# A four-layer transformer kernel on eight cores: fewer normalisations, scales moved into masks and rounding, one-pass reciprocals, another order

## The chip, the cores and the metric

The kernel runs on all eight cores of one Trainium2 chip. Each core holds 4 of the 32 sequences and computes on its own; there is no traffic between cores. The metric is the device time of one execution in microseconds, that of the slowest core. TensorE is the matmul engine (PE in the profile), VectorE is DVE, ScalarE is ACT, GpSimd is POOL and SyncE, which issues nearly all transfers, is SP.

## The reference

`x` is (32, 128, 256) in float32, `ctx` has the same shape. Four residual layers follow each other, each on a normalised input and gated by a tanh:

```
def norm(x): return (x - mean(x)) / sqrt(var(x) + 1e-5)
x = x + tanh(g_xattn[0]) * cross_attention(norm(x), ctx)          # 16 heads of 16
x = x + tanh(g_ffn[0])   * ragged_attention(norm(x))              # 8 heads of 32
x = x + tanh(g_xattn[1]) * norm(x) * decayed_sums(ctx * ctx)      # r = 0.9 r + ctx*ctx
x = x + tanh(g_ffn[1])   * relative_and_experts(norm(x))
```

`ragged_attention(s)` normalises its input again, `xn = norm(s) * w + b`. The 128 tokens are four slices of 32; slice e uses only the first 256 / 2^e channels of `xn` for queries, keys and values, and the same number of output channels; then `s` is added. `relative_and_experts(s)` normalises again too, runs attention of 16 heads with a relative position term, adds `s` to get `src`, normalises a third time, `x2`, and adds 32 experts of width 128, of which a sigmoid router keeps the best 4 per token:

```
h = relu(einsum('bsd,edh->bseh', x2, keys))
src + einsum('bseh,ehd,bse->bsd', h, values, gate)
```

So the ragged layer has two normalisations of the same rows in sequence, and the relative layer, whose input is the sum behind the decayed layer, has two as well (of that sum, and of the result).

## The kernel before

One core works through 12 steps, (layer, sequence) for the layers cross, ragged and relative and 4 sequences each; the decayed layer is folded into the start of the relative steps. A sequence is one tile of 128 tokens by 256 channels. Ahead of a step stand its normalisations, in parts (`norms`): VectorE takes the statistics (`stats`: one `bn_stats`, one `bn_aggr`), GpSimd makes 1/sqrt(var + eps) (`invert`: an addition and a power, each of one column), VectorE applies it (`apply`). A cross step has one such round, a ragged step two (x to t, then t to `xn`, with `x += tanh(g) * t` in between for the residual), a relative step three ahead of `xn` (for the decayed layer; x to `aux`; `aux` to `xn`) and one behind the layer.

`xn` is transposed by TensorE, copied by ScalarE into `xnT` (in ragged steps with zeros where slices have no channels), and projected to keys and queries (`proj_T`: 8 matmuls of 128x128x128 in float32, 16 records in the profile). Cross and ragged queries are then put on the rows of their heads by VectorE (`place`, with the masks `own` and `own_bias`); relative ones are split in two float16 parts and picked by 0/1 matrices (`set_picks`, `pick_terms`). Units of four heads follow: scores, a maximum on VectorE, exponentials on ScalarE, transposition, a copy, the product with the values. Then `inverses` takes the reciprocals of a step's 16 (ragged: 8) sums and spreads them over 256 columns; TensorE transposes these, and `norm_heads` multiplies.

The experts' weights arrive in 16 chunks of two experts, a key and a value part each, in four stage buffers. Each part is scaled by a power of two on GpSimd (`scale_chunk`, L661), rounded to float16 on ScalarE (`split_high`, L1033) and the rest is taken on GpSimd (`split_low`, L668). The experts run in two groups of two sequences, 16 pairs of experts each: `hidden` (L898), `hidden_high` on ScalarE, `hidden_low` on VectorE, `outputs` (L919), and `add_outputs` on VectorE (L1279). Each product takes three float16 passes. The second group needs the last relative step; the first group only the second one.

The scales of the queries (`QK_SCALE`) are multiplied into the weights: VectorE does it for the cross layer, GpSimd for the others (L691).

The order of each engine's instructions is fixed at build time. `timetable` holds a stage for every piece of work with its engine, a cost in nanoseconds and its inputs, and lays them out greedily by urgency: the remaining way to the end plus `HASTE` of the step and `STAGE_HASTE` of the kind of stage. The engines then issue in that order and wait on semaphores, so the table's costs set an order and no time.

Of the kernel before, what the change touches and what calls it, by code (L numbers as in the profile page):

```python
# [20 lines left out]
ALU = mybir.AluOpType  # L21
# [114 lines left out]
def last_in_bank(bank, k, *i):  # L136
# [4 lines left out]
HASTE = [-6000, 0, 2000, 1000, -6000, 0, 6000, -6000, 3000, 1000, 2000, 4000]  # L141

EXPERTS = ("hidden", "hid_high", "hid_low", "outputs", "added")
WEIGHTS = ("stage", "scale", "split_high", "split_low", "fetch", "scale_wq")

STAGE_HASTE = dict(added=-1000, choose=-42000, constants=-43000, copy_v=-47000, decayed=54000, decayed_copy=63000, expert_T=18000, expert_copy=40000, expert_low=9000,
                   fetch=14000, heads=6000, hid_high=-35000, high=-7000, input_copy=1000, inverse_T=3000, inverse_copy=6000, inverses=6000, logits=-16000, low=-16000,
                   max=1000, norm=2000, out=-1000, pick=27000, pick_copy=-35000, place=5000, pos_high=26000, pos_load=32000, pos_low=19000, pos_store=83000,
                   positions=28000, rel=1000, rel_copy=1000, rel_load=8000, rel_store=18000, router_exp=54000, rstd=67000, scale=-59000, scale_queries=49000,
                   scale_wq=-85000, select=-2000, shift=-20000, source=-99000, split_high=-67000, split_low=-59000, square=119000, stage=-64000, tanh=-30000,  # L150
                   transpose=3000, unselect=11000, update=-1000, v=-9000, zero=-38000)
PATIENCE, IDLE = 100, 43
# [13 lines left out]
def arrival(stage):  # L166

    name, n, u = stage
    if name == "fetch":
        return list(FETCHES.values())[n][0]  # L170
    if name == "stage":
        return STAGE_START
    return {"norm": 3400 if n == 0 else 11000, "scale_queries": 7200, "qk": 8200 if n == 0 else 12500, "tanh": 7600, "v": 15000, "copy_v": 18500}.get(name, 0)


def timetable():
# [31 lines left out]
    add("dve", "scale_queries", 0, 0, 1050, [])  # L208
# [3 lines left out]
    for n in range(STEPS):  # L212
# [3 lines left out]
        for part in range(layer + 2):  # L216
            first = [("update", before(n), 0)] + ([("decayed_copy", b, 0)] if rel else []) if part == 0 else [("rstd", n, part - 1)]
            if part == layer + 1:
                first += [("input_T", n - 2, 0), ("norm", n - 1, kind(n - 1) + 1)]
            ns = {(0, 0): 550, (0, 1): 320, (1, 0): 550, (1, 1): 1400, (1, 2): 320, (2, 0): 1170, (2, 1): 1080, (2, 2): 1000, (2, 3): 320}[layer, part]  # L220
            add("dve", "norm", n, part, ns, first)
            if part <= layer:
                add("pool", "rstd", n, part, 1100 if rel and part == 0 else 890, [("norm", n, part)])
        ready = ("norm", n, layer + 1)
        if not rel:
            add("pool", "bias", n, 0, 700, [ready, ("constants", 0, 0)])
# [4 lines left out]
        add("pe", "qk", n, 0, 1970 if layer == CROSS else 1790, [("input_copy", n, 0), ("scale_queries", 0, 0), ("scale_wq", layer, 0)], takes=3)  # L231
# [7 lines left out]
        else:  # L239
            add("dve", "place", n, 0, 1115, [("qk", n, 0), ("scale_queries", 0, 0), ("scores", n - 2, units(n - 2) - 1)], frees=3)  # L240
# [37 lines left out]
        add("dve", "update", n, 0, (400, 800, 1410)[layer], [("out", n, 0), ("bias", n, 0), ("constants", 0, 0)], frees=shared)  # L278
# [112 lines left out]
def norm_index(i, n):  # L391

    return sum(kind(j) >= min(i, RELATIVE) for j in range(n + 1))
# [25 lines left out]
def build(nc, a, out):  # L419
    with ExitStack() as ctx:  # L420
# [25 lines left out]
        m["key_scale"], m["val_scale"] = sb("key_scale", [P, 1]), sb("val_scale", [P, 1])  # L446
# [10 lines left out]
        var, rstd = sb("var", [P, B, 4]), sb("rstd", [P, B, 4])  # L457
# [64 lines left out]
        consts_set, tanh_done, scaled, bq_scaled, wq_scaled = sem("consts_set"), sem("tanh_done"), sem("consts_scaled"), sem("bq_scaled"), [sem(f"{layer}_wq_scaled") for layer in LAYERS]  # L522
# [4 lines left out]
        t0_ready, products_ready, src_ready, xn_ready, bias_added = sem("t0_ready"), sem("products_ready"), sem("src_ready"), sem("xn_ready"), sem("bias_added")  # L527
# [23 lines left out]
        with nc.Block() as block:  # L551
# [71 lines left out]
            def _(pool):  # L623
                nc.gpsimd.memset(m["eps"][:], EPS).then_inc(consts_set, 1)
                nc.gpsimd.memset(m["minushalf"][:], -0.5).then_inc(consts_set, 1)
                nc.gpsimd.memset(m["key_scale"][:], KEY_SCALE).then_inc(consts_set, 1)
                nc.gpsimd.memset(m["val_scale"][:], VAL_SCALE).then_inc(consts_set, 1)

                nc.gpsimd.memset(v[:], 0.0).then_inc(v_zeroed, 1)
                pool.wait_ge(consts_set, 4)  # L630

                def invert(i, n):
# [3 lines left out]
                    gates = sum(kind(j) == RELATIVE for j in range(n)) if i == 0 else 0  # L636
# [62 lines left out]
            def _(pe):  # L699
# [27 lines left out]
                def queries_keys(n):  # L727
# [5 lines left out]
                    if batch(n) == 0:  # L733
                        pe.wait_ge(wq_scaled[kind(n)], 1)
# [612 lines left out]
```

## Time and profile before

| | us |
|---|---|
| median of 3 runs | 273.88 |
| lowest, highest run | 273.26, 287.96 |
| profiled execution | 275.6 |
| its span, slowest core (core 4) | 273.8 |
| spans of all cores | 266.5 to 273.8 |
| median span of cores 0 to 3, 4 to 7 | 268.5, 272.9 |
| granted TensorE clock, cores 0 to 3, 4 to 7 | 0.984, 0.978 of full |

The profile is of one execution, on the core that took longest. Its span runs from the first to the last instruction; the time of the execution is 1.8 us longer. TensorE's durations overlap, since matmuls are pipelined: the row of a matmul of 256 columns reads 0.27 us, while one starts every 0.11. A row's "idle before" names what ended the wait.

### The profile page before, as it was taken

Reading aid. Unit: us, or ns where it says so; the run is one execution under the profiler, and the core shown is the slowest. Engines: PE = TensorE matmul, PEld = TensorE weight load, DVE = VectorE, ACT = ScalarE, POOL = GpSimd, SP = SyncE. Lnnn points to the kernel's source line nnn. Section 1 sums busy time; section 2 is a strip of 40 time slices with the busy share of each in tenths; the row PEclk is TensorE's granted clock in tenths of the full one; section 3 lists DMA queues with packets and bytes.
Section 4 is the critical chain, followed back from the end, with each engine's and each line's share of the span. In section 5 each row is a group of like instructions: output and inputs, shape, how many; then the busy total and the mean of one; then the engine's idle time right before and its main releaser. Section 6 shows DMA issues by size and latency. Waiting matters only on the chain.

```text
span 273.8 us, 6188 instructions; the slowest of 8 cores (266.5 to 273.8 us)
## 1 busy us (share of the span) xinstructions
PE 238.3 (87%) x2008; PEld 184.5 (67%) x2008; DVE 212.2 (78%) x562; ACT 153.1 (56%) x535; POOL 109.9 (40%) x156
## 2 busy tenths in 40 slices
PE   0578999997979867979869879999999999999993
PEld 0556876775767656645545746778787789888882
DVE  1267558788898986878876556897998999988886
ACT  2055569797648737779988587572641151221210
POOL 4037699999988996797620010000000200000000
PEclk9999999999989989999995699999999999999999
DMA  7999656530513222576664055544000001000001
GB/s 121 298 241 280 206 116 178 145 79 23 134 43 114 73 82 78 160 218 206 156 219 152 12 192 147 168 151 143 12 2 4 0 2 41 0 0 4 2 0 38
DMA packets 29214, 29.01 MB, mean 106 GB/s; under 512 B 2176, under 2 KB 25984, under 8 KB 29056
## 3 DMA queue, kind: packets, MB, share of 16 engines
q1 hardware_dynamic: 28752, 28.55, 36.4%
q8 instruction: 17, 0.28, 0.4%
q14 instruction: 13, 0.11, 0.2%
q10 hardware_dynamic: 432, 0.08, 0.1%
HBM read 19.18 MB, written 9.44 MB: 105 GB/s over the span
## 4 chain that ended last, share of the span: by engine, by line
PE 46%; DVE 17%; issue 10%; ACT 10%; POOL 8%; DMA 6%; DVEq 0%; SPq 0%; ACTq 0%
PE bank L898 12%; PE bank L919 11%; PE bank L724 7%; ACT probs L1001 5%; PE bank L806 3%; DVE t L1279 3%; PE bank L824 3%; DMA ctxT<-in_ctxT 3%; DMA rel_shifted<-rel_scratch 2%; POOL keys_lo L668 2%; PE bank L836 2%; DVE q_own L1266 2%; DVE probsT L1208 1%; POOL vals_staged L661 1%; DMA rel_scratch<-rel_rows 1%
## 5 line engine op out<-in xcount | busy, mean ns | idle before, releaser
L1279 DVE SCALAR_TENSOR_TENSOR t<-bank,gate,t 128x256 f32<-128x256 f32 x124 | 52.5, 476 | 4.8 <-PE bank L919 4.6
L1053 ACT ACTIVATE q_own<-bank 128x512 f16<-128x512 f32 x32 | 19.0, 595 | 54.7 <-PE bank L919 33.4
L919 PE MATMUL bank<-vals_hi,q_own 128*128 128x256 f16 x256 | 47.7, 273 | 0.4 <-DVE q_own L1266 0.3
L638 POOL TENSOR_TENSOR var<-mean_var,eps 128x1 f32<-128x1 f32 x28 | 6.7, 238 | 97.4 <-DVE mean_var L1098 97.2
L1001 ACT ACTIVATE probs<-bank,neg_max 128x128 f32<-128x128 f32 x96 | 33.7, 364 | 19.5 <-DVE neg_max L1202 18.5
L919 PE MATMUL bank<-vals_lo,q_own 128*128 128x256 f16 x128 | 34.9, 273 | 0.0
L824 PE MATMUL bank<-shape_constants,probs 128*128 128x128 f32 x160 | 26.4, 290 | 4.3 <-DVE probsT L1208 2.3
L1001 ACT ACTIVATE probs<-rel_shifted,neg_max 128x128 f32<-128x128 f32 x64 | 24.8, 393 | 6.4 <-DVE neg_max L1197 6.4
L919 PEld LDWEIGHTS bank<-vals_hi,q_own 128*128 128x128 f16 x256 | 25.1, 98 | 4.0 <-DVE q_own L1266 0.6
L898 PE MATMUL bank<-x2T_hi,keys_hi 128*128 128x256 f16 x128 | 24.4, 272 | 1.3 <-DVE q_own L1266 1.3
L824 PEld LDWEIGHTS bank<-shape_constants,probs 128*128 128x128 f32 x160 | 19.0, 148 | 9.6 <-issue 4.3
L1208 DVE COPY probsT<-bank 128x512 f32<-128x512 f32 x28 | 19.1, 683 | 7.4 <-PE bank L824 6.5
L898 PE MATMUL bank<-x2T_hi,keys_lo 128*128 128x256 f16 x128 | 24.4, 273 | 0.0
L898 PE MATMUL bank<-x2T_lo,keys_hi 128*128 128x256 f16 x128 | 24.4, 272 | 0.0
L1266 DVE SCALAR_TENSOR_TENSOR q_own<-bank,q_own 128x512 f16<-128x512 f32 x32 | 21.9, 683 | 2.4 <-ACT q_own L1053 2.2
L1202 DVE TENSOR_REDUCE neg_max<-bank 128x4 f32<-128x512 f32 x24 | 16.4, 687 | 9.2 <-PE bank L806 8.9
L806 PE MATMUL bank<-k_all,q_own 32*128 32x128 f32 (+1 forms) x192 | 17.0, 326 | 3.7 <-DVE k_all L1176 3.7
L836 PE MATMUL bank<-probsT,v 128*32 128x128 f32 x320 | 20.0, 285 | 0.3 <-DVE probsT L1208 0.2
L1001 ACT ACTIVATION_READ_ACCUMULATOR probs<-bank,neg_max 128x1 f32 x96 | 19.5, 203 | 0.0
L806 PEld LDWEIGHTS bank<-k_all,q_own 32*128 32x128 f32 (+1 forms) x192 | 12.6, 209 | 8.8 <-issue 6.2
L640 POOL TENSOR_TENSOR rstd<-var,minushalf 128x1 f32<-128x1 f32 x28 | 15.9, 568 | 2.2
L668 POOL TENSOR_TENSOR keys_lo<-keys_staged,keys_hi 128x512 f16<-128x512 f32 x12 | 14.4, 1203 | 2.1 <-ACT keys_hi L1033 2.1
(142 smaller groups left out, 532.1 us busy)
## 6 DMA issues: line engine op xcount, KB each, us to landing
rel_scratch<-rel_rows SPq DMA_DIRECT2D x8, 512.0 KB, 4.0
rel_shifted<-rel_scratch SPq DMA_DIRECT2D x16, 256.0 KB, 3.9
rel_scratch<-cross_weights SPq DMA_DIRECT2D x8, 512.0 KB, 4.0
keys_staged<-in_keys SPq DMA_DIRECT2D x24, 128.0 KB, 3.0
vals_staged<-in_values SPq DMA_DIRECT2D x12, 256.0 KB, 4.2
cross_weights<-in_cross_weights SPq DMA_DIRECT2D x2, 512.0 KB, 8.4
ragged_weights<-in_ragged_weights SPq DMA_DIRECT2D x1, 1024.0 KB, 15.4
relative_weights<-in_relative_weights SPq DMA_DIRECT2D x2, 512.0 KB, 6.4
```

The source lines that it names most:

```text
L668: nc.gpsimd.tensor_tensor(lo, scaled_w, hi, ALU.subtract).then_inc(lo_split, 1)
L724: ins = nc.tensor.matmul(ps[:, t, :], w[:, k, t * P:(t + 1) * P], src[:, k, :], start=(k == 0), stop=(k == KT - 1))
L806: ins = nc.tensor.matmul(score_part(k, i), q_own[rows, n % 2, p, t, :], k_all[rows, n % 2, t, :], start=True, stop=True)
L824: ins = nc.tensor.transpose(banks[pT_bank(k)][:, i * S:(i + 1) * S], pr[:, k % 2, i, :], m["ident"])
L836: ins = nc.tensor.matmul(psY[32 * r:32 * r + 32, t, :], v[:, b, side, t * P + 32 * r:t * P + 32 * r + 32], prT[:, k % 2, i, :], start=(sid ...
L898: ins = nc.tensor.matmul(banks[hidden_bank(q)][:, j * width:(j + 1) * width], keys[kp][:, k, CHUNK * c + j, :], x2p[xp][:, k, group * widt ...
L919: ins = nc.tensor.matmul(banks[bank][:, t * D:(t + 1) * D], hT[q % 2][hp][:, j * width + t * P:j * width + (t + 1) * P], vals[vp][:, e, :] ...
L1001: ins = nc.scalar.activation(pr[:, k % 2, i, :], own_scores, ACT.Exp, bias=nmax[:, k % 2, i:i + 1], accum_out=sums[:, b, h:h + 1])
L1053: nc.scalar.activation(hT[q % 2][0][:], banks[hidden_bank(q)], ACT.Relu).then_inc(h_hi, 1)
L1208: nc.vector.tensor_copy(prT[:, k % 2], banks[pT_bank(k)].rearrange("p (h s) -> p h s", h=4)).then_inc(pT_copied_dve, 1)
L1266: nc.vector.scalar_tensor_tensor(hT[q % 2][1][:], banks[hidden_bank(q)], 0.0, hT[q % 2][0][:], ALU.max, ALU.subtract).then_inc(h_ready, 1)
L1279: nc.vector.scalar_tensor_tensor(acc[:, b], part, own, acc[:, b], ALU.mult, ALU.add).then_inc(y_added, 1)
```

## The change

Nine edits, in the words of the code:

- Ragged steps: the second normalisation is not computed from rows but from the first one's variance v. One `invert` gives two results side by side, (v + eps)^-0.5 and (v (1 + eps) + eps^2)^-0.5, by one power over two columns; the second one makes `xn` straight from x. The residual becomes `x = x * (1 + k) - mean * k` with k = tanh(g) / sqrt(v + eps), whose rows GpSimd writes to `keep`; VectorE applies them in a part of its own behind `xn`.
- Relative steps: `xn` likewise comes straight from x and the second statistics; `aux` is still made, behind `xn`.
- `scale_queries` and `scale_wq` are gone. The scales are in the masks `own` (`own_masks`) and in the picking matrices (`set_picks`, on queries only).
- Expert weights: ScalarE rounds straight from the stage buffer with the power of two as its scale; GpSimd scales the same buffer in place behind that, now with `tensor_scalar` and a constant instead of `tensor_tensor` and a broadcast column; then it takes the rest.
- `inverses`: one reciprocal that reads the sums broadcast to 256 columns.
- Ragged projections: matmuls of the second half of the channels run over the first 32 tokens only.
- `HASTE`, `STAGE_HASTE` and `IDLE` have new values, and the table new costs and inputs for what changed, so all engines' orders are other ones.

```diff
-            add("pool", "scale", c, i, 1000, [("stage", c, 0)])
-            add("act", "split_high", c, i, 530, [("scale", c, i)])
-            add("pool", "split_low", c, i, 1120, [("split_high", c, i)])
-    for later in (RAGGED, RELATIVE):
-        add("pool", "scale_wq", later, 0, 1500, [fetched("ragged" if later == RAGGED else "relative_qk")])
+            add("act", "split_high", c, i, 530, [("stage", c, 0)])
+            add("pool", "scale", c, i, 800, [("split_high", c, i)])
+            add("pool", "split_low", c, i, 1170, [("scale", c, i)])
...
-        add("pe", "qk", n, 0, 1970 if layer == CROSS else 1790, [("input_copy", n, 0), ("scale_queries", 0, 0), ("scale_wq", layer, 0)], takes=3)
+        add("pe", "qk", n, 0, (1970, 1300, 1790)[layer], [("input_copy", n, 0), *([fetched("ragged")] if n == step(RAGGED, 0) else [fetched("relative_qk")] if n == step(RELATIVE, 0) else [])], takes=3)
...
+                    twice = i == 0 and kind(n) == RAGGED or i == 1
+                    own, turn = (mv[:, b, i, 1:2], padded[i])
                     pool.wait_ge(var_ready[i], count)
-                    nc.gpsimd.tensor_tensor(var[:, b, i:i + 1], mv[:, b, i, 1:2], m["eps"][:], ALU.add).then_inc(var_padded[i], 1)
-                    pool.wait_ge(var_padded[i], count + gates)
-                    ins = nc.gpsimd.tensor_tensor(rstd[:, b, i:i + 1], var[:, b, i:i + 1], m["minushalf"][:], ALU.pow)
+                    nc.gpsimd.tensor_tensor(var[:, b, i:i + 1], own, m["eps"][:], ALU.add).then_inc(var_padded[i], 1)
+                    turn += 1
+                    if twice:
+                        nc.gpsimd.tensor_scalar(var[:, b, i + 1:i + 2], own, 1.0 + EPS, EPS * EPS, ALU.mult, ALU.add).then_inc(var_padded[i], 1)
+                        turn += 1
+                    pool.wait_ge(var_padded[i], turn)
+                    last = i + 2 if twice else i + 1
+                    ins = nc.gpsimd.tensor_tensor(rstd[:, b, i:last], var[:, b, i:last], m["minushalf"][:].to_broadcast([P, last - i]), ALU.pow)
...
+                    if kind(n) == RAGGED:
+                        pool.wait_ge(rstd_ready[i], count)
+                        nc.gpsimd.tensor_tensor(keep[:, b, 0:1], rstd[:, b, 0:1], m["tg"][:, 2:3], ALU.mult).then_inc(var_padded[i], 1)
+                        turn += 1
+                        pool.wait_ge(var_padded[i], turn)
+                        nc.gpsimd.tensor_scalar(keep[:, b, 1:2], mv[:, b, 0, 0:1], keep[:, b, 0:1], -1.0, ALU.mult, ALU.mult).then_inc(keep_ready, 1)
+                        nc.gpsimd.tensor_scalar(keep[:, b, 2:3], keep[:, b, 0:1], 1.0, None, ALU.add).then_inc(keep_ready, 1)
...
-                    pool.wait_ge(staged[i], 16 * (KT + 1) * (c // STAGES + 1))
-                    w, power = (vst[i].rearrange("p c d -> p (c d)"), m["val_scale"]) if part else (kst[i].rearrange("p k c h -> p (k c h)"), m["key_scale"])
-                    nc.gpsimd.tensor_tensor(w, w, power[:].to_broadcast([P, CHUNK * D]), ALU.mult).then_inc(weights_scaled, 1)
+                    pool.wait_ge(hi_split, 2 * c + part + 1)
+                    w, power = (vst[i].rearrange("p c d -> p (c d)"), VAL_SCALE) if part else (kst[i].rearrange("p k c h -> p (k c h)"), KEY_SCALE)
+                    nc.gpsimd.tensor_scalar(w, w, power, None, ALU.mult).then_inc(weights_scaled, 1)
...
-                    for t in range(KT):
-                        for k in range(KT):
-                            ins = nc.tensor.matmul(ps[:, t, :], w[:, k, t * P:(t + 1) * P], src[:, k, :], start=(k == 0), stop=(k == KT - 1))
+                    for t in range(KT):
+                        for k in range(KT):
+                            seen = wide if k else S
+                            ins = nc.tensor.matmul(ps[:, t, 0:seen], w[:, k, t * P:(t + 1) * P], src[:, k, 0:seen], start=(k == 0), stop=(k == KT - 1), skip_group_check=wide < S)
...
-                        apply(0, n, tb, xb).then_inc(t0_ready, 1)
-                        dve.wait_ge(t0_ready, batch(n) + 1)
-                        stats(1, tb, b)
-
-                        chain.link(nc.vector.scalar_tensor_tensor(xb, tb, m["tg"][:, 2:3], xb, ALU.mult, ALU.add))
...
-                        apply(1, n, xn[:, n % 2], tb).then_inc(xn_ready, 1)
...
+                    elif kind(n) == RAGGED:
+                        dve.wait_ge(keep_ready, 2 * batch(n) + 2)
+                        nc.vector.tensor_scalar(xb, xb, keep[:, b, 2:3], keep[:, b, 1:2], ALU.mult, ALU.add).then_inc(residual_ready, 1)
...
-                        apply(1, n, ab, xb).then_inc(src_ready, 1)
-                        dve.wait_ge(src_ready, b + 1)
-                        stats(2, ab, b)
...
-                    chain.link(nc.vector.reciprocal(rec[:, b, 0:heads], sums[:, b, 0:heads]))
-                    nc.vector.tensor_copy(y[:, b].rearrange("p (h d) -> p h d", h=heads),
-                                          rec[:, b, 0:heads].unsqueeze(2).to_broadcast([P, heads, D // heads])).then_inc(inv_ready, 1)
+                    nc.vector.reciprocal(y[:, b].rearrange("p (h d) -> p h d", h=heads), sums[:, b, 0:heads].unsqueeze(2).to_broadcast([P, heads, D // heads])).then_inc(inv_ready, 1)
```

In the table the inverses' cost stays at 450 ns. The other parts of the diff are the semaphores for the above.

## Rows read from the trace of the kernel before

**Rows 1.** The page: busy time, share and instructions of each engine.

```profile
PE 238.3 (87%) x2008; PEld 184.5 (67%) x2008; DVE 212.2 (78%) x562; ACT 153.1 (56%) x535; POOL 109.9 (40%) x156
```

**Rows 2.** Windows: stretch, its length, each engine's busy us (count), PEclk, DMA, GB/s.

```profile
20.00:60.00 40.00, 38.52 (x344) 29.28 (x343) 28.23 (x69) 29.07 (x125) 34.46 (x42) 1.00 0.63 174
60.00:140.00 80.00, 68.00 (x557) 49.13 (x552) 66.40 (x179) 60.85 (x219) 66.71 (x90) 0.96 0.42 120
140.00:166.00 26.00, 21.64 (x145) 13.91 (x144) 15.70 (x45) 19.63 (x65) 1.77 (x4) 0.80 0.38 131
166.00:225.00 59.00, 56.84 (x525) 45.32 (x524) 52.60 (x130) 28.20 (x90) 1.78 (x4) 1.00 0.23 69
225.00:267.00 42.00, 41.90 (x385) 37.58 (x386) 37.30 (x99) 9.50 (x19) 0.00 (x0) 1.00 0.02 8
```

**Rows 3.** Line 898, experts: duration ns min/median/max, first and last start.

```profile
L898 PE MATMUL bank<-x2T_hi,keys_hi x128: 269/272/283, 166.5 to 265.3; 128*128 128x256 f16 x128
```

**Rows 4.** Timeline of TensorE, matmuls (PE) and weight loads (PEld): start, us, what.

```profile
60.17 1.86 PEld L724 LDWEIGHTS bank<-xnT,ragged_weights 128*128 128x128 f32 x16 [0.20 <-issue]
...
79.52 3.39 PE L724 MATMUL bank<-xnT,ragged_weights 128*128 128x128 f32 x16
...
151.13 3.75 PE L724 MATMUL bank<-xnT,relative_weights 128*128 128x128 f32 x16 [0.28 <-ACT xnT L952]
...
224.83 0.52 PEld L879 LDWEIGHTS bank<-selw,xnT 128*128 128x128 f32 x4 [0.30 <-issue]
```

**Rows 5.** Instructions by line and form, VectorE's normalisations: busy us, mean ns, idle before.

```profile
L1098 DVE BATCH_NORM_AGGREGATE mean_var<-bn_stats 128x2 f32<-128x6 f32 x28 | 5.0, 177 | 1.2
L1130 DVE SCALAR_TENSOR_TENSOR x_all<-t,tanh_gates,x_all 128x256 f32<-128x256 f32 x4 | 2.6, 662 | 0.0
L1106 DVE TENSOR_SCALAR t<-x_all,mean_var,rstd 128x256 f32<-128x256 f32 x4 | 2.5, 636 | 0.8 <-POOL rstd L640 0.8
L1096 DVE BATCH_NORM_STATS2 bn_stats<-t 128x6 f32<-128x256 f32 x4 | 1.7, 422 | 0.2
```

**Rows 6.** Timeline of VectorE at the first relative step.

```profile
92.85 0.18 DVE L1098 BATCH_NORM_AGGREGATE mean_var<-bn_stats 128x2 f32<-128x6 f32 x1
...
98.43 0.40 DVE L1106 TENSOR_SCALAR xn<-aux_all,mean_var,rstd 128x256 f32<-128x256 f32 x1
```

**Rows 7.** Timeline of GpSimd at the same place.

```profile
93.59 0.60 POOL L640 TENSOR_TENSOR rstd<-var,minushalf 128x1 f32<-128x1 f32 x1
...
96.59 0.63 POOL L640 TENSOR_TENSOR rstd<-var,minushalf 128x1 f32<-128x1 f32 x1
```

**Rows 8.** Timeline of TensorE, with idle time before a row and its releaser.

```profile
78.87 0.71 PE L806 MATMUL bank<-k_all,q_own 64*128 64x128 f32 x8 [1.53 <-DVE k_all L1176]
...
98.89 0.44 PE L718 MATMUL bank<-shape_constants,xn 128*128 128x128 f32 x2 [1.40 <-DVE xn L1106]
```

**Rows 9.** By line and form: reciprocals of three sizes and the copy, VectorE.

```profile
L1214 DVE COPY y<-rec 128x256 f32<-128x256 f32 x12 | 6.5, 543 | 0.4
L1213 DVE RECIPROCAL rec<-sums 128x16 f32<-128x16 f32 x8 | 2.0, 244 | 1.7 <-ACT probs L1001 1.7
L1255 DVE RECIPROCAL sel<-sel 128x32 f32<-128x32 f32 x4 | 1.4, 353 | 0.1
L1213 DVE RECIPROCAL rec<-sums 128x8 f32<-128x8 f32 x4 | 0.8, 190 | 0.0
```

**Rows 10.** By line and form: GpSimd's power, variance, scaling, memset and constant multiplication.

```profile
L640 POOL TENSOR_TENSOR rstd<-var,minushalf 128x1 f32<-128x1 f32 x28 | 15.9, 568 | 2.2
L661 POOL TENSOR_TENSOR keys_staged<-keys_staged,key_scale 128x512 f32<-128x512 f32 x12 | 12.7, 1062 | 0.1
L638 POOL TENSOR_TENSOR var<-mean_var,eps 128x1 f32<-128x1 f32 x28 | 6.7, 238 | 97.4 <-DVE mean_var L1098 97.2
L629 POOL MEMSET v<- 128x2048 f32 x1 | 1.8, 1804 | 0.0
L691 POOL TENSOR_SCALAR ragged_weights<-ragged_weights 128x512 f32<-128x512 f32 x1 | 1.5, 1497 | 0.1
```

More of the change, by code:

```diff
@@ L214, in timetable @@
         rel, shared = layer == RELATIVE, shared_bank(n)
[L216 to L220, printed above, removed]
+        stats_parts, own = (1, 1, 2)[layer], (1, 1, 2)[layer]
+        for part in range((2, 3, 4)[layer]):
+            first = [("update", before(n), 0)] + ([("decayed_copy", b, 0)] if rel else []) if part == 0 else [("rstd", n, min(part, stats_parts) - 1)]
+            if part == own:
+                first += [("input_T", n - 2, 0), ("norm", n - 1, (1, 1, 2)[kind(n - 1)])]
+            ns = {(0, 0): 550, (0, 1): 320, (1, 0): 550, (1, 1): 320, (1, 2): 400, (2, 0): 1170, (2, 1): 1080, (2, 2): 320, (2, 3): 320}[layer, part]
             add("dve", "norm", n, part, ns, first)
-            if part <= layer:
-                add("pool", "rstd", n, part, 1100 if rel and part == 0 else 890, [("norm", n, part)])
-        ready = ("norm", n, layer + 1)
+            if part < stats_parts:
+                add("pool", "rstd", n, part, (890, 1700, 1100 if part == 0 else 1150)[layer], [("norm", n, part)])
+        ready, kept = ("norm", n, own), ("norm", n, (1, 2, 3)[layer])
         if not rel:
-            add("pool", "bias", n, 0, 700, [ready, ("constants", 0, 0)])
+            add("pool", "bias", n, 0, 700, [kept, ("constants", 0, 0)])
         if layer == RAGGED:
@@ L277, in timetable @@
         add("pe", "out", n, 0, 870 if rel else 1050, [("heads", n, 0)], takes=shared)
-        add("dve", "update", n, 0, (400, 800, 1410)[layer], [("out", n, 0), ("bias", n, 0), ("constants", 0, 0)], frees=shared)
+        add("dve", "update", n, 0, (400, 800, 1410)[layer], [("out", n, 0), kept, ("bias", n, 0), ("constants", 0, 0)], frees=shared)
         if rel:
@@ L391, in norm_index @@
 def norm_index(i, n):
-    return sum(kind(j) >= min(i, RELATIVE) for j in range(n + 1))
+    return sum(i == 0 or kind(j) == RELATIVE for j in range(n + 1))
 def wait(eng, sem, value):
@@ L732, in queries_keys @@
                         pe.wait_ge(w_loaded[CROSS], 16)
-                    if batch(n) == 0:
-                        pe.wait_ge(wq_scaled[kind(n)], 1)
+                    if n == step(RAGGED, 0):
+                        pe.wait_ge(w_loaded[RAGGED], 16)
+                    if n == step(RELATIVE, 0):
+                        pe.wait_ge(relative_loaded[0], 16)
                     take(3, "qk" if kind(n) == RELATIVE else "placed")
@@ L972, in set_picks @@
                             for other in range(2):
-                                ins = nc.scalar.activation(own_terms[:, :, :, other, part] if i else own_terms[:, :, :, part, other], one, ACT.Copy)
+                                ins = nc.scalar.activation(own_terms[:, :, :, other, part] if i else own_terms[:, :, :, part, other], one, ACT.Copy, scale=1.0 if i else QK_SCALE[RELATIVE])
                             ins.then_inc(picks_set, 1)
@@ L1077, in scale_queries @@
                     dve.wait_ge(own_ready, 4)
-                    dve.wait_ge(bq_scaled, 2)
+                    for layer in (CROSS, RAGGED):
+                        nc.vector.tensor_scalar(own[:, layer], own[:, layer], QK_SCALE[layer], None, ALU.mult).then_inc(own_ready, 1)
+                    dve.wait_ge(own_ready, 6)
+                    dve.wait_ge(small_loaded, 32)
                     for layer in (CROSS, RAGGED):
@@ L1169, in place @@
                     if n == 0:
[L1170 removed]
+                        dve.wait_ge(own_ready, 8)
                     if n >= 2:
```

101 lines of the change are left out of this document (46 added, 55 removed).

## The prediction, made before the changed kernel was run

> **What bounds the kernel now.** I read the page's busy times first, then the windows table, then the instructions by line and form, and last the timeline of the place where the layers change. TensorE is busy for 238.3 of 273.8 us, VectorE 212.2, GpSimd 109.9 [rows 1]. The windows show stages with different limits [rows 2]. From 225 to 267 us TensorE is busy 41.90 of 42: the experts' matmuls alone, and nothing on another engine matters. From 166 to 225 it is busy 56.84 of 59. The first expert matmul starts at 166.5 and the last ones at about 266 [rows 3], so the tail holds about 100 us that no part of this diff shortens. Ahead of it TensorE idles 1.5 us between 20 and 60, 12.0 between 60 and 140 and 4.4 between 140 and 166: 17.9 us, the most that any better flow can win, apart from what the clock costs. In 60 to 140 VectorE is busy 66.4 of 80 and GpSimd 66.7 of 80, both in an order fixed at build time, so an instruction that waits there holds everything behind it. That stage decides.
>
> **Change, part by part.**
>
> *Narrower projections.* In the ragged step the matmuls of the second input half see 32 columns instead of 128. The order's table grants this 490 ns a step. Sixteen weight loads of a full ragged projection take 1.86 us, a spacing of 0.11 us. Four loads of the router product, whose moving side has only 32 columns, take 0.52 us: 0.19 for one and 0.11 for each further one [rows 4]. The spacing is the same with a quarter of the columns, so the load sets it. I take 0. If the spacing did follow the columns, 8 of 16 records would save three quarters of 0.11 us: 0.66 us a step, 2.6 us in all; that is the other bound.
>
> *One normalisation for two.* Ragged steps lose the pass to t (2.5 us for four), its statistics (1.7 and 0.7) and the gated addition to x (2.6) [rows 5], 7.5 us together, and gain one two-scalar pass over x, of the kind of the pass to t: 2.5. The relative steps lose the statistics over aux, 2.4. VectorE is relieved of 7.4 us, all before 166. The scaling of the cross queries on VectorE is one short instruction beside the first loads and counts nothing. The latency matters more. At the first relative step the statistics end at 93.03 (92.85 + 0.18) and xn starts at 98.43: between them stand a pass to aux, statistics and a second inversion on GpSimd, in both queues' order [rows 6, 7]. With one inversion GpSimd needs 0.2 + 0.24 + 0.6 us and about 0.3 of handing over, so xn can start at 94.4, 4.0 us earlier. TensorE's wait charged to it is 1.40 us; one of 1.53 us in the ragged stage is charged to a VectorE result that stands behind such chains [rows 8]. Bounds: 1.4 us and the 12.0 us of idle time in 60 to 140. I take -4.0: one entry to the relative layer, which lies ahead of every expert matmul. What is late next is not on VectorE alone: the scratch stores and loads of the relative scores still follow.
>
> *Reciprocals over 256 columns.* Now 12 short reciprocals (0.244 us at 16 columns, 0.190 at 8) and 12 copies at 0.543 us make 0.77 us a step. With 32 columns a reciprocal takes 0.353 us, so one more column costs (0.353 - 0.190)/24 = 6.8 ns, and 256 columns cost 0.353 + 224 x 6.8 ns = 1.88 us [rows 9]. That is +1.1 us a step, +13.2 us for 12, of which ten, +11, lie before 166. The other end: if it ran as one plain pass it would cost the copy's 0.543, and save 0.23 a step. I take 1.88, since three sizes lie on one line. With the relief of 7.4, VectorE has 3.6 us more to do before 166, while it idles 13.6 us in 60 to 140; the inversions also stand between the last exponentials and the head products of their own batch, while other batches fill TensorE. On the path I take +2.0; bounds 0 and 11. The Trainium skill (VectorE: DVE Perf Modes, First, the fixed hardware budget) says that a reciprocal runs as an iterative divide with a repeat count of 8. By its 0.96 GHz that makes an estimated 2.1 us for 256 columns, so 12 of them would add 16 us rather than 13; the rows' slope agrees with the direction, at 6.8 ns rather than 8.3.
>
> *GpSimd.* The 32 scalings by a broadcast tensor (1.06 us each) become tensor-by-constant instructions and move behind ScalarE's high part, which now starts as soon as the DMA lands; ScalarE's cost is unchanged, since the factor rides on its scale. The two constant multiplications now in the trace, on the same 128x512 f32, take 1.49 us each, longer than the two-tensor form. The low end is a quarter of the 1.80 us memset of 2048 columns, 0.45 us [rows 10]. The order's table says 800 ns for it, and said 1500 for the two that were measured at 1.49. I take 1.49, the same operation and size: 32 x 0.43 = +13.8 us. The two query scalings go: -3.0. Eight inversions of 0.24 + 0.57 go: -6.5. New are about 20 one-column instructions (the second variance in 8 inversions, three kept rows in 4 ragged steps) at 0.24: +4.8. The two-column power is taken at the one-column price. Net +9.1 us, of GpSimd's 18.8 us idle between 20 and 140. From 140 to 166 GpSimd is busy for 1.77 us only [rows 2], so the weights were split 26 us before the first expert and their lateness alone costs nothing; inversions queued behind them do. I take +1.0; with the low end GpSimd would be 24 us lighter, with the table's 0.8 us 13 lighter. Memory traffic and SP's queue keep their transfers; a stage buffer is released at the same low part as before.
>
> *Order and clock.* The order cannot be costed by rows; it is taken at 0. But three projections of 16 matmuls ran at the lower clock, the first at 79.52 with 3.39 us and the last at 151.13 with 3.75, where a full-clock one is done in some 2 us [rows 4]; the granted clock is 0.96 of full in 60 to 140 and 0.80 in 140 to 166 [rows 2]. They follow stretches with idle TensorE, and cost some 4.5 us together. With shorter waits I take -1.0; bounds -4.5 and +1.5, one more such projection.
>
> Sum: 0 - 4.0 + 2.0 + 1.0 - 1.0 = -2.0 us against the profiled execution's own 275.6 us (span 273.8 and 1.8 around it). The median shown is 273.88, 1.7 below that execution, so -2.0 gives 271.9.
>
> **Rivals.**
>
> *Light scalings, tighter order: faster.* The constant multiplication costs 0.8 us or less in the flat form, GpSimd loses 13 us or more instead of gaining 9, and the inversions come on time. For it: the table distinguishes 800 from 1500. Against it: two rows at 1.49. Then the entries to the ragged and the relative layer gain their full 2.9 and 4.0 us, the clock gives back 3.0, the reciprocals still cost 2.0: -7.9, about 266. The same side is reached without it if the new order fills half of the 17.9 us of idle TensorE. Together 0.36. The Trainium skill (GPSIMD Engine Reference, Elementwise, side-by-side cycle accounting) gives 769 ns for 512 elements in the best one-pass loop; by it the scalings would be 9 us lighter in all than now, not 14 heavier. The trace disagrees so far, at 1.49 us.
>
> *Reciprocals on the path: slower.* Each delays its batch by 1.1 us and every VectorE instruction behind it. If the new order leaves no other work ready, ten of them cost 11 us, less 4.0 for the folds: +7, about 281. It decides when more than some seven of the ten are waited for by TensorE. For it: VectorE is 83% busy in 60 to 140, and the table still prices the step at 450 ns, so the order is laid out for work that is 1.4 us shorter than it would be. Against it: four batches are interleaved. 0.14.
>
> *GpSimd runs behind its order: slower.* At 1.49 us against a planned 0.8, the 32 scalings put it up to 22 us behind plan by the last of them; what its idle time does not absorb delays the inversions. Of 9.1 us net some 8 would reach the entry, less 2: +6, about 280. It decides when GpSimd has no gap before an inversion in the ragged stage. 0.10.
>
> *Hidden change.* The tail starts no earlier because the relative scores' transfers and exponentials set its start, and all gains ahead are idle time elsewhere: 0, 273.9. This is within 2% and counted with the forecast: 0.40.
>
> **Numbers.** About 2% is what a measurement of this kernel can tell from no change. Faster by over 2% (under 268.4) has 0.36, within 2% 0.40, slower (over 279.4) 0.24. The forecast's own range is 268 to 278. The range for 8 in 10 reaches to the fast rival with its bound on idle time half used, and to the slow ones: 262.5 to 280.5.
>
> **What would show it.** A reciprocal row near 1.88 us and x12; a POOL tensor-scalar row of 128x512, x32, near 1.49 against 0.8; the same 0.11 us spacing in ragged projections; xn of the first relative step 3 to 4 us sooner after its statistics; the first expert matmul at about 164.5 instead of 166.5, and the 100 us behind it unchanged. The prediction fails if the start of the experts moves by more than 4 us either way, or if the stretch behind it changes length because relative work left over for it is packed otherwise.

## The result: 9% slower, and the profile after

| | before | after |
|---|---|---|
| median | 273.57 us | 299.07 us |
| ratio to before, 95% interval | | 1.0917 (1.0877 to 1.0957) |
| profiled execution's span, slowest core | 273.8 | 298.7 |
| first expert matmul, start | 166.5 | 188.8 |
| last row of the same group, start | 265.3 | 291.2 |

The page of the changed kernel: busy time of each engine, then its shares of the chain that ended last.

```profile
PE 249.0 (83%) x2008; PEld 189.6 (63%) x2008; DVE 214.9 (72%) x513; ACT 154.5 (52%) x535; POOL 120.2 (40%) x156
...
PE 42%; POOL 30%; DVE 11%; issue 8%; ACT 5%; DMA 3%; DVEq 0%; SPq 0%; ACTq 0%
```

One of the four runs before was in the chip's slower state (287.96 us in the table ahead of the prediction), and the ratio leaves such runs out. GpSimd's total is 10.3 us up against [rows 1], close to the forecast 9.1. Its share of the span is 40% as before. Yet 30% of the chain that ended last now runs through GpSimd, where it was 8% before. The average tells nothing here; the place does.

The windows, cut at the first expert matmul. Columns as in [rows 2]; behind the length, the pairs of busy time and count are TensorE, its weight loads, VectorE, ScalarE and GpSimd.

```profile
20.00:60.00 40.00, 36.17 (x296) 28.10 (x294) 23.62 (x47) 27.33 (x113) 29.02 (x34) 0.93 0.64 187
60.00:140.00 80.00, 64.29 (x479) 48.66 (x480) 55.58 (x125) 49.37 (x185) 71.53 (x88) 0.83 0.28 73
140.00:188.00 48.00, 38.99 (x271) 23.17 (x270) 32.31 (x77) 35.47 (x119) 13.48 (x18) 0.82 0.48 153
188.00:246.00 58.00, 54.98 (x491) 41.96 (x490) 51.37 (x119) 25.54 (x83) 1.77 (x4) 0.97 0.23 70
246.00:292.00 46.00, 45.79 (x418) 40.70 (x417) 41.34 (x108) 12.32 (x26) 0.00 (x0) 1.00 0.02 7
```

```profile
L913 PE MATMUL bank<-x2T_hi,keys_hi x128: 269/273/421, 188.8 to 291.2; 128*128 128x256 f16 x128
```

The second fence is line 913, the experts' first product, which was line 898 in [rows 3]. The experts start 22.3 us later. From their first to their last row it was 98.8 us and is 102.4, so 3.6 us more come in the tail. From 60 to 140 us GpSimd is the busiest engine (71.5 of 80), while VectorE fell from 66.4 to 55.6 and TensorE from 68.0 to 64.3. VectorE is not loaded, it waits. The granted clock in that stretch fell from 0.96 to 0.83: TensorE, which idled for 15.7 us of the 80 (12.0 before), ran part of what it had at its lower level, 1.2 GHz.

The instructions by line and form that the change made or re-made:

```profile
L1216 DVE RECIPROCAL y<-sums 128x256 f32<-128x256 f32 x12 | 20.9, 1743 | 0.6 <-ACT probs L1016 0.5
L677 POOL TENSOR_SCALAR vals_staged<-vals_staged 128x512 f32<-128x512 f32 x12 | 18.3, 1528 | 0.0
L677 POOL TENSOR_SCALAR keys_staged<-keys_staged 128x512 f32<-128x512 f32 x12 | 18.2, 1515 | 4.9 <-ACT keys_hi L1048 4.0
L677 POOL TENSOR_SCALAR ctx_squares<-ctx_squares 128x512 f32<-128x512 f32 x8 | 12.0, 1502 | 0.3
L1116 DVE TENSOR_SCALAR xn<-x_all,mean_var,rstd 128x256 f32<-128x256 f32 x12 | 7.0, 586 | 12.2 <-POOL rstd L642 12.2
L1143 DVE SCALAR_TENSOR_TENSOR x_all<-t,rstd,x_all 128x256 f32<-128x256 f32 x4 | 3.9, 972 | 5.1 <-POOL rstd L647 5.1
L642 POOL TENSOR_TENSOR rstd<-var,minushalf 128x2 f32<-128x2 f32 x8 | 5.7, 716 | 0.7
```

A multiplication by a constant takes 1.51 us on GpSimd where the two-input form takes 1.06 [rows 10], and where the order's table has 0.8. The reciprocal of 256 columns takes 1.743 us against 0.77 for the two steps. The xn passes wait 12.2 us in all for GpSimd's power, and the passes that apply the decayed layer (line 1143) another 5.1.

The first place where it breaks, and the longest single wait, is the first ragged step. First GpSimd, then VectorE, both from the changed kernel's timeline.

```profile
35.41 1.50 POOL L677 TENSOR_SCALAR keys_staged<-keys_staged 128x512 f32<-128x512 f32 x1 [3.95 <-ACT keys_hi L1048]
36.99 1.16 POOL L684 TENSOR_TENSOR keys_lo<-keys_staged,keys_hi 128x512 f16<-128x512 f32 x1
...
54.64 1.49 POOL L677 TENSOR_SCALAR ctx_squares<-ctx_squares 128x512 f32<-128x512 f32 x1
56.21 1.15 POOL L684 TENSOR_TENSOR vals_lo<-ctx_squares,vals_hi 128x512 f16<-128x512 f32 x1
...
58.37 0.73 POOL L642 TENSOR_TENSOR rstd<-var,minushalf 128x2 f32<-128x2 f32 x1
```

```profile
51.54 0.18 DVE L1111 BATCH_NORM_AGGREGATE mean_var<-bn_stats 128x2 f32<-128x6 f32 x1
...
59.20 0.41 DVE L1116 TENSOR_SCALAR xn<-x_all,mean_var,rstd 128x256 f32<-128x256 f32 x1 [5.97 <-POOL rstd L642]
```

Eight scalings and eight subtractions stand in one row from 35.41 to 57.4, with no gap. The statistics are ready at 51.72, and the power that turns them into a scale starts at 58.37, because its place is behind the sixteen (and behind two short memsets). At the table's 0.8 us the eight scalings would be 8 x 0.7 = 5.6 us shorter and the row would end at 51.8: just when the statistics come. The order fits its price, and the price is wrong. The row also begins late: GpSimd idled 3.95 us ahead of it for ScalarE's rounding, and the first scaling starts at 35.41, where in the kernel before, with the scaling ahead of the rounding, it starts at 29.07. VectorE then stands still for 5.97 us in front of xn, and what is queued behind xn on it stands with it. TensorE's next idle row shows who waits at the end of that line, a transposition of reciprocals (line 859).

```profile
63.55 0.69 PE L859 MATMUL bank<-shape_constants,y 128*128 128x128 f32 x2 [6.73 <-DVE y L1216]
```

A second wait of the kind stands at the last relative step. From 100.57 to 151.1 GpSimd has no gap, with fourteen of the scalings in it, and VectorE waits for the first inversion of that step, whose statistics were ready at 142.75:

```profile
150.10 1.28 DVE L1143 SCALAR_TENSOR_TENSOR x_all<-t,rstd,x_all 128x256 f32<-128x256 f32 x1 [4.30 <-POOL rstd L647]
```

### The profile page after: what moved, and what is told of

It reads as the page before. It is cut to its first block, busy times and chain, and to the rows that moved or that the text cites. A ratio compares the mean times of both kernels' runs of the same rounds, so it can differ in the third digit from the quotient of the medians.

```text
span 298.7 us, 6142 instructions; the slowest of 8 cores (289.0 to 298.7 us)
## 1 busy us (share of the span) xinstructions
PE 249.0 (83%) x2008; PEld 189.6 (63%) x2008; DVE 214.9 (72%) x513; ACT 154.5 (52%) x535; POOL 120.2 (40%) x156
## 4 chain that ended last, share of the span: by engine, by line
PE 42%; POOL 30%; DVE 11%; issue 8%; ACT 5%; DMA 3%; DVEq 0%; SPq 0%; ACTq 0%
PE bank L913 12%; PE bank L934 10%; POOL keys_staged L677 5%; PE bank L736 5%; POOL vals_staged L677 5%; POOL keys_lo L684 5%; POOL vals_lo L684 5%; DVE t L1281 3%; DMA ctxT<-in_ctxT 3%; POOL ctx_squares L677 3%; PE bank L839 3%; ACT probs L1016 3%; POOL rstd L642 2%; PE bank L821 2%; PE bank L851 2%
## 5 line engine op out<-in xcount | busy, mean ns | idle before, releaser
L1281 DVE SCALAR_TENSOR_TENSOR t<-bank,gate,t 128x256 f32<-128x256 f32 x124 | 51.5, 474 | 0.2 <-PE bank L934 0.2
L934 PE MATMUL bank<-vals_hi,q_own 128*128 128x256 f16 x256 | 48.7, 273 | 0.8 <-DVE t L1281 0.7
L1068 ACT ACTIVATE q_own<-bank 128x512 f16<-128x512 f32 x32 | 19.1, 596 | 57.3 <-PE bank L913 55.0
L635 POOL TENSOR_TENSOR var<-mean_var,eps 128x1 f32<-128x1 f32 x20 | 4.6, 229 | 105.8 <-DVE mean_var L1111 105.7
L839 PE MATMUL bank<-shape_constants,probs 128*128 128x128 f32 x160 | 28.9, 310 | 1.0 <-ACT probs L1016 0.9
L934 PEld LDWEIGHTS bank<-vals_hi,q_own 128*128 128x128 f16 x256 | 25.1, 98 | 5.7 <-issue 2.0
L839 PEld LDWEIGHTS bank<-shape_constants,probs 128*128 128x128 f32 x160 | 20.6, 158 | 7.0 <-ACT probs L1016 2.8
L1216 DVE RECIPROCAL y<-sums 128x256 f32<-128x256 f32 x12 | 20.9, 1743 | 0.6 <-ACT probs L1016 0.5
L1016 ACT ACTIVATION_READ_ACCUMULATOR probs<-bank,neg_max 128x1 f32 x96 | 20.6, 214 | 0.0
L677 POOL TENSOR_SCALAR keys_staged<-keys_staged 128x512 f32<-128x512 f32 x12 | 18.2, 1515 | 4.9 <-ACT keys_hi L1048 4.0
L821 PE MATMUL bank<-k_all,q_own 32*128 32x128 f32 (+1 forms) x192 | 18.2, 322 | 2.2 <-DVE k_all L1179 2.1
L821 PEld LDWEIGHTS bank<-k_all,q_own 32*128 32x128 f32 (+1 forms) x192 | 13.7, 208 | 7.5 <-issue 4.9
```

The source lines that it names most:

```text
L677: nc.gpsimd.tensor_scalar(w, w, power, None, ALU.mult).then_inc(weights_scaled, 1)
L821: ins = nc.tensor.matmul(score_part(k, i), q_own[rows, n % 2, p, t, :], k_all[rows, n % 2, t, :], start=True, stop=True)
L839: ins = nc.tensor.transpose(banks[pT_bank(k)][:, i * S:(i + 1) * S], pr[:, k % 2, i, :], m["ident"])
L934: ins = nc.tensor.matmul(banks[bank][:, t * D:(t + 1) * D], hT[q % 2][hp][:, j * width + t * P:j * width + (t + 1) * P], vals[vp][:, e, :] ...
L1016: ins = nc.scalar.activation(pr[:, k % 2, i, :], own_scores, ACT.Exp, bias=nmax[:, k % 2, i:i + 1], accum_out=sums[:, b, h:h + 1])
L1068: nc.scalar.activation(hT[q % 2][0][:], banks[hidden_bank(q)], ACT.Relu).then_inc(h_hi, 1)
```

## Experiments

Each ratio is to the kernel before, measured on the same chip; "us" gives it times 273.6. Lines of code are those of the changed kernel unless said.

**One part undone in the changed kernel.** The order's table is untouched in the first three, so each engine has the changed kernel's order.

Scaling by two inputs:

```diff
-nc.gpsimd.tensor_scalar(w, w, power, None, ALU.mult).then_inc(weights_scaled, 1)
+nc.gpsimd.tensor_tensor(w, w, power[:].to_broadcast([P, CHUNK * D]), ALU.mult).then_inc(weights_scaled, 1)
```

> The changed kernel with one part undone: the 32 scalings of the expert weights are two-input multiplications by a broadcast column again, in the same places of the same order. Theory A, GpSimd runs behind its order since each scaling takes 1.51 us where the table has 0.8: the scalings fall to about 1.06 us, GpSimd loses 14 us in all, the unbroken run of GpSimd work between 103 and 149 us breaks up, and of the 25 us lost at least 15 come back: 275 to 284 us. Theory B, the reciprocals of 1.74 us hold VectorE: GpSimd gets lighter but the time stays at 290 or more. Theory C, the new order is bad whatever the prices: 290 or more as well.

1.038 (1.032 to 1.044), about 284.0 us. Of the 25 us, 14.7 come back. The order is the same, instruction for instruction, and the wait at the first ragged step shrinks from 5.97 us to 1.90:

```profile
54.58 0.41 DVE L1119 TENSOR_SCALAR xn<-x_all,mean_var,rstd 128x256 f32<-128x256 f32 x1 [1.90 <-POOL rstd L645]
```

VectorE's waits for GpSimd's powers, 12.2 and 5.1 us in the changed kernel, are 4.7 us in all here. This is the run that shows the mechanism: only the scaling's duration differs, and the inversions come sooner. The experts start at 174.4 and GpSimd is busy for 31.4 us of the stretch from 103 to 149, which it had filled with 43.5 (windows of both kernels, same columns as above; first the changed kernel, then this one):

```profile
103.00:149.00 46.00, 37.80 (x298) 26.90 (x289) 33.16 (x83) 31.45 (x102) 43.45 (x48) 0.96 0.38 115
```

```profile
103.00:149.00 46.00, 37.70 (x282) 25.23 (x281) 37.87 (x82) 33.49 (x112) 31.44 (x42) 0.91 0.46 146
```

The expected 275 to 284 is met at its upper end (with 14.7 us back where at least 15 were expected). GpSimd's queue is the largest cause, not the only one.

Two-step reciprocal:

```diff
-nc.vector.reciprocal(y[:, b]..., sums[:, b, 0:heads].unsqueeze(2).to_broadcast([P, heads, D // heads])).then_inc(inv_ready, 1)
+chain.link(nc.vector.reciprocal(rec[:, b, 0:heads], sums[:, b, 0:heads]))
+nc.vector.tensor_copy(y[:, b]..., rec[:, b, 0:heads].unsqueeze(2).to_broadcast([P, heads, D // heads])).then_inc(inv_ready, 1)
```

> The changed kernel with one part undone: a short reciprocal and a spreading copy again, in the same places. Theory A (GpSimd's scalings): VectorE loses 12 x 1.0 = 12 us of work, of which it has plenty idle, and the time falls by 1 to 4 us, to 295 to 298. Theory B (reciprocals on the path): 280 to 288 us. Theory C (order): 295 or more.

1.081 (1.074 to 1.087), about 295.7. VectorE loses 10.6 us of work and the time 3.0. This is what theory A said (theory C, 295 or more, allows it too), and by itself it would acquit the reciprocals.

Both undone:

> The changed kernel with both undone, scalings by two inputs and reciprocals in two steps; folded normalisations, scales in the masks, narrow projections and the new order stay. Theories A and B together (prices of two instructions are the whole loss): 266 to 275 us, at or below the kernel before. Theory C (the order itself is bad): 285 or more. If the gain of this run is just the sum of the gains of the two single ones, the two causes act apart.

1.011 (1.007 to 1.015), about 276.6; experts from 167.5. It lies 1.6 us above the range of A and B together and far under that of C: the two instructions are 22 of the 25 us. The sum of the single gains is 17.7 and the joint one 22.1: the reciprocals cost 7.4 us where GpSimd is light and 3.0 where it is heavy. So the gains are not additive, and the order of undoing decides what each gets: the scalings are worth 14.7 us undone first and 19.1 undone second. The acquittal was wrong.

**The price in the table.** Only the number differs; no instruction does. But all five engines' orders are laid out anew from it.

```diff
-            add("pool", "scale", c, i, 800, [("split_high", c, i)])
+            add("pool", "scale", c, i, 1500, [("split_high", c, i)])
```

> The changed kernel with one number of the order's table changed: a scaling is priced at 1500 ns instead of 800. No instruction differs, only the engines' orders. Theory A in its form that the wrong price does the harm (inversions laid out behind too much weight work): the same 120 us of GpSimd work, but inversions go ahead of it, 280 to 288 us. If it is the amount of GpSimd work and not its place: 293 or more.

1.057 (1.052 to 1.062), about 289.2: 9.5 us come back with the very same work. GpSimd of this kernel at the same place:

```profile
49.67 1.49 POOL L677 TENSOR_SCALAR ctx_squares<-ctx_squares 128x512 f32<-128x512 f32 x1
51.24 0.19 POOL L635 TENSOR_TENSOR var<-mean_var,eps 128x1 f32<-128x1 f32 x1
51.51 0.19 POOL L638 TENSOR_SCALAR var<-mean_var 128x1 f32<-128x1 f32 x1
51.79 0.73 POOL L642 TENSOR_TENSOR rstd<-var,minushalf 128x2 f32<-128x2 f32 x1
```

The power starts at 51.79 instead of 58.37. The xn passes' wait for it fell from 12.2 to 1.8 us in all:

```profile
DVE xn L1116 <- POOL rstd L642: 1.8, 3, 1.0
```

The experts begin at 176.6. Same instructions, same durations, other places: the places alone are worth 9.5 us. Its 289.2 lies between the two forms expected, 280 to 288 and 293 or more, and meets neither.

A second run with a price moved warns against putting the whole 9.5 us down to the inversions. It has both dear instructions undone and the scaling priced at 1000, which is nearer to the measured 1.05 than 800 is.

> The changed kernel with scalings and reciprocals undone, and the scaling priced at 1000 ns in the order's table, as before, instead of 800; the searched weights stay. If what is left of the loss comes from the price: 270 to 274. If not: 276 to 280.

1.034 (1.029 to 1.039), about 282.9: 6 us slower than with 800, and above both ranges. So an order laid out anew moved the time by some 6 us for reasons that no row here settles. Of the 9.5 us above, the rows support the shorter waits, 5.97 us at the first ragged step among them; that these make the 9.5 is not shown.

**One part alone in the kernel before**, in its own order. Scaling by a constant (line 661 of the kernel before):

> The kernel before with one part of the change alone: the 32 scalings are multiplications by a constant, in the order of before. GpSimd's work grows by 14 us. Theory A1, the dear instruction alone makes the loss, wherever it stands: 285 or more, as much as undoing it gave back (14 us). Theory A2, it takes the dear instruction and an order that has inversions behind weight work: the order of before has some room (GpSimd is 17% idle from 60 to 140), so 277 to 283 us.

1.039 (1.031 to 1.047), 10.6 us more, about 284.2; experts from 172.4. It falls between A2's 283 and A1's 285, and its interval holds both. What stands is the comparison: the order of before, laid out for 1.0 us scalings, loses 10.6 us where the changed kernel's, laid out for 0.8, loses 14.7 to 19.1. One-pass reciprocals:

> The kernel before with one part of the change alone: one reciprocal of 256 columns per step, in the order of before. VectorE's work grows by some 12 us, ten of the twelve before the experts. If it is hidden beside other work, as it was in the changed kernel where undoing it gave 2 us: 274 to 277. If GpSimd's queue had hidden it there and it is on the path in its own right, as the 8 us between the runs with both and with only the scaling undone say: 279 to 284.

1.034 (1.030 to 1.037), 9.2 us more, about 282.8; experts from 170.6. This is the second form expected. Twelve reciprocals take 20.9 us on VectorE where the two steps took 9.3 [rows 9], 11.6 us more, and some four fifths of that reach the end. In an order where GpSimd does not hide them they are on the path. Both together:

> The kernel before, in its own order, with the multiplications by a constant and the one-pass reciprocals together; alone they cost it 10.5 and 8.8 us. If they act on two different engines one after the other on the path, the costs add: 291 to 294. If one hides the other: 285 to 289. The distance from this run to the changed kernel's 299 is what the order adds.

1.064 (1.057 to 1.070), 17.4 us more, about 291.0, nearly the sum of 19.8. The changed kernel stands at 25.1 although its folds save work. The 7.7 us between them belong to what else differs: the order, the rounding put ahead of the scaling, and against them what the folds save. The expected text gives them to the order; this run does not split them.

**The order's weights.** The changed kernel, whole, with `HASTE`, `STAGE_HASTE` and `IDLE` of before (the expected texts call the new ones the searched weights):

> The changed kernel with all its instructions, the dear ones too, but with the order's weights of the kernel before. If the searched weights, laid out for 0.8 us scalings, make the order brittle: 288 to 294. If any order built on that price suffers so: 297 to 302.

1.098 (1.091 to 1.105), about 300.4, in the second range. So the new weights are not at fault: with the old ones, and the same wrong price, the loss is as large. With the two dear instructions undone as well:

> The changed kernel with scalings and reciprocals undone, and in addition the order's weights (urgency by step, urgency by kind of stage, idle price) of the kernel before; the folded normalisations, masks and narrow projections stay. If the searched order is what keeps the folded kernel 3 us above the kernel before: 266 to 272. If the folding itself gives nothing: 274 to 278. If the old weights suit the new stages badly: over 280.

1.016 (1.010 to 1.022), about 278.0, against 1.011 with the new weights. With old weights or new, the re-laid kernel stays above the kernel before although its two dear instructions are gone. These runs do not say which of the rest takes the folds' gain: the scaling's price of 0.8 us (it takes 1.06 here), the rounding put first and the narrow projections are all still in them.

**What the other parts are worth**, each in the kernel before and in its order. Every engine's order is that of the kernel before. The folds keep the old stages' places: xn is made where t or aux was, and the dropped stages issue nothing.

> The kernel before with the folded normalisations alone (both kinds), in the order of before: xn is made where the pass to t or to aux stood, the other pass follows where xn stood, and the stages of the dropped inversions and statistics are empty. VectorE loses some 7 us, GpSimd 2 us, and xn is ready some 3 us earlier. If the folds are worth what the prediction took (4 us, or a little more): 267 to 271. If their slots in an order laid out for two rounds give nothing back: 272 to 275.

0.992 (0.989 to 0.995), 2.2 us gained, about 271.4, between the two ranges; experts from 164.3. Scales in the masks:

> The kernel before with the query scales in the masks and picking matrices alone; GpSimd loses its two multiplications of 1.5 us, which stood at 27.5 and 37.8 us. GpSimd's queue binds before 60 us: 271 to 272.5. It doesn't: 273 to 275.

0.998 (0.995 to 1.0003), about 273.0: not told from nothing. Narrow projections:

> The kernel before with the narrow projections alone. If the weight load sets the spacing of 0.11 us, a ragged projection still takes 1.8 to 1.95 us and the time is unchanged: 273 to 275. If the columns do: 1.3 us a projection and up to 2.6 us less: 271 to 272.

1.011 (1.006 to 1.015), about 276.5, slower than either range. The loads of one ragged projection, first in [rows 4], then here:

```profile
61.97 1.86 PEld L726 LDWEIGHTS bank<-xnT,ragged_weights 128*128 128x128 f32 x16 [0.20 <-issue]
```

1.86 us with 128 columns, 1.86 with half of the matmuls at 32. Half of the matmuls have lost three quarters of their columns, and nothing is won. By the Trainium skill (TensorE: Matmul & The Clock Gate, LDWEIGHTS (loading the stationary operand)) a weight load takes a time set by its columns, for 128 of them 128/1.2 = 107 ns; the trace agrees, with a spacing of 0.11 us. Why the kernel became 3 us slower was not found.

**The best version.** Folds, masks and narrow projections together in the order of before, then the same without the narrow projections:

> The kernel before with folds, masks and narrow projections together, in the order of before, with the scaling by two inputs and ahead of the rounding, and the two-step reciprocal. If the three are sound and only two instructions and the order spoiled the change, this beats the kernel before: 266 to 270. If they give nothing: 273 to 276.

0.988 (0.984 to 0.992), about 270.4, just above the range of 266 to 270.

> The kernel before with folds and masks, without the narrow projections, in the order of before: the version that the runs so far point to. If the narrow projections are a small loss, as alone (2.5 us), 268 to 271; if they are nothing, the same as with them, 270 to 272.

0.989 (0.986 to 0.993), about 270.6, with the experts from 162.8:

```profile
L920 PE MATMUL bank<-x2T_hi,keys_hi x128: 269/273/283, 162.8 to 261.9; 128*128 128x256 f16 x128
```

Both beat the kernel before, by 1.2% and 1.1%. That is little, but both intervals leave out 1. They cannot be told apart; the narrow projections neither help nor hurt beside the folds.

The account, from the cheapest version up: folds, masks and narrow projections 270.4; the new order, its prices and the rounding ahead of the scaling, +6.2; the one-pass reciprocals, +7.4; the constant scalings, +14.7; together 298.7. Undone in the other order the last two terms are 19.1 and 3.0. The 6.2 was not split: how much the rounding put first costs by itself was not tried, and 6 us is also what one small change of a price moved the time by.

## Why the prediction was wrong, point by point

The sum said -2.0 us and the kernel became 25.1 us slower, outside the range of 262.5 to 280.5.

*What bounds the kernel* held in the main: 22.3 of the 25 us appear ahead of the experts, and the longest wait stands just before the stage from 60 to 140 that was named. The experts' tail, said to be out of the diff's reach, went from 98.8 to 102.4 us.

*Narrower projections, 0*: right in the projection, where the spacing is the load's. As a term of the time, 0 fits beside the folds (270.4 against 270.6); alone it was +2.9, for a reason not found.

*One normalisation for two, -4.0*: mis-sized. At the first relative step the time between statistics and xn fell from 5.4 us (93.03 to 98.43) to 2.7 in the changed kernel, by 2.7 where 4.0 were forecast:

```profile
112.25 0.18 DVE L1111 BATCH_NORM_AGGREGATE mean_var<-bn_stats 128x2 f32<-128x6 f32 x1
...
115.11 0.66 DVE L1116 TENSOR_SCALAR xn<-x_all,mean_var,rstd 128x256 f32<-128x256 f32 x1
```

But the folds alone, in the order of before, gave only 2.2 us of time. And at the first ragged step xn came 7.5 us after its statistics (51.72 to 59.20), since there GpSimd's queue and not the number of rounds set the distance.

*Reciprocals, +2.0*: the duration was good (1.88 forecast, 1.743 measured), the share on the path was not. I let 3.6 us of net work disappear in 13.6 us of idle time. Idle time of an engine with a fixed order is not a place to put work. Alone they cost 9.2 us, near the bound of 11 that I had set and not taken; in the changed kernel they cost 3.0 or 7.4, with the heavy scalings or without. The rival that had them on the path, with a chance of 0.14, was right in kind and was not the main cause. By the repeat count that the Trainium skill gives (VectorE: DVE Perf Modes, First, the fixed hardware budget) the estimate was 2.1 us; the row says 1.743, and (1.743 - 0.353)/224 = 6.2 ns a column.

*GpSimd, +1.0*: this is the step that failed; the constant scalings cost 14.7 us on the path, and 19.1 with the reciprocals already undone. The price (1.49 forecast, 1.51 measured) and the net work (+9.1 forecast, +10.3 measured) were right. The sentence that the weights' lateness costs nothing and only "inversions queued behind them do" named the mechanism, and then 18.8 us of idle time were again taken as room. Both halves of the evidence were on the table: a price of 0.8 in the order's table and 1.49 in the trace. Together they mean that an inversion laid out directly behind n scalings comes up to n x 0.7 us late, 5.6 us behind the first eight. The dear instruction costs 10.6 us in an order laid out for 1.0 us, and 14.7 to 19.1 in the one laid out for 0.8. The rival "GpSimd runs behind its order" had the cause and its place with a chance of 0.10; its +6 was too small. It charged the net work once; the waits came at five xn passes and three decayed ones, 17.3 us of VectorE's time (18.1 us with every wait for a GpSimd power, against 5.9 in the kernel before). How these add up to the 14.7 us was not worked out.

*Order, 0*: a term put at nothing since no row could price it. It is part of the 6.2 us left when both dear instructions are undone, and the 9.5 us that came back with another price in the table are its as well.

*Clock, -1.0*: the sign was wrong. The granted clock went from 0.96 to 0.83 between 60 and 140 us. What it adds to the loss was not worked out; a loss needs no such drop, since with the one-pass reciprocals alone in the kernel before it was 0.94 in that stretch, and 9.2 us were lost.

```profile
60.00:140.00 80.00, 66.27 (x534) 48.54 (x532) 67.12 (x166) 57.00 (x209) 65.84 (x92) 0.94 0.39 113
```

*The light scaling* as a rival fell: the Trainium skill's 769 ns for 512 elements in the best one-pass loop (GPSIMD Engine Reference, Elementwise — side-by-side cycle accounting) is half of what this instruction takes in every run here, 1.49 to 1.53 us. The rival had 0.36 of the chance together with a better order, and the two rows at 1.49 deserved more weight against it.

## What to carry to other kernels

Where each engine's order is fixed from a table of costs, compare the table with the trace first: an instruction that takes longer than its entry can delay everything queued behind it, by up to the difference times the number ahead, and no average of idle time shows it. Look for short instructions that others wait for (here an inversion of one or two columns) behind long rows of work that nobody waits for. A run that undoes one of two faults can acquit the other; undo both as well.

## What the runs showed of the hardware that was not expected

On GpSimd a multiplication of 128x512 float32 by a constant takes 1.49 to 1.53 us and the same by a broadcast column 1.04 to 1.14 (means of each run's groups), in place, in every run: one input is dearer than two. A power over two columns takes 0.716 us against 0.561 over one. A reciprocal on VectorE costs 6.2 to 6.8 ns for each further output column, though its 8 or 16 distinct inputs are repeated: 1.743 us where a reciprocal of 16 and a spreading copy take 0.244 + 0.543.
